# Twelve down-projections of layer 0 in f32, without halves

**Profiler page.** The page is one execution under the profiler, slowest core; times in us unless marked ns, Lnnn a source line. Parts: engine busy times, 40 slices in busy tenths (PEclk is TensorE's granted clock), DMA queues, the critical chain, the costliest instruction groups (busy, mean ns, idle before and its releaser), DMA issues.

```text
span 648.4 us, 19898 instructions
## 1 busy us (share of the span) xinstructions
PE 593.1 (91%) x7679; PEld 467.7 (72%) x7679; DVE 507.1 (78%) x1168; ACT 336.0 (52%) x627; POOL 115.6 (18%) x214
## 2 busy tenths in 40 slices
PE   6999999999779988989997799999987999999983
PEld 3647999975479988989996444444445898898983
DVE  6698999966799999998892785454667797969872
ACT  3542000014268888988882552223015897978872
POOL 2000000000153033323241100000002023333423
PEclk9999999998989999999998999999996999999998
DMA  9903000000679899999814770000014796969862
GB/s 296 346 1 132 4 2 4 2 4 2 212 295 337 325 326 309 341 331 316 318 20 92 273 278 1 0 1 1 0 50 153 255 323 204 357 195 331 261 188 37
DMA packets 33560, 112.19 MB, mean 173 GB/s; under 512 B 4945, under 2 KB 5537, under 8 KB 33329
## 3 DMA queue, kind: packets, MB, share of 16 engines
q1 hardware_dynamic: 28464, 105.10, 44.4%
q0 software_dynamic: 2640, 4.46, 4.8%
q10 hardware_dynamic: 2352, 1.23, 0.9%
HBM read 103.17 MB, written 7.60 MB: 171 GB/s over the span
## 4 chain that ended last, share of the span: by engine, by line
PE 65%; DVE 16%; issue 7%; ACT 6%; DMA 3%; POOL 1%; POOLq 0%; SPq 0%; ACTq 0%; DVEq 0%
PE pb L1958 12%; PE pb L1960 11%; PE pb L1959 11%; PE pb L2088 9%; DVE r_split L1260 7%; PE pb L2228 4%; ACT r_split L930 3%; PE pb L2081 3%; PE pb L2263 2%; PE pb L2082 2%; PE pb L2265 2%; PE pb L2264 2%; DMA r_stage<-in_chunks 2%; DVE r_work L1750 1%; DVE r_work L1675 1%
## 5 line engine op out<-in xcount | busy, mean ns | idle before, releaser
L1958 PE MATMUL pb<-r_work,r_split 128*128 128x144 f16 (+9 forms) x800 | 143.9, 223 | 16.5 <-DVE r_work L1763 5.1
L1260 DVE SCALAR_TENSOR_TENSOR r_split<-r_stage,r_split 128x1024 f16<-128x1024 f32 (+1 forms) x104 | 142.7, 1384 | 18.2 <-ACT r_split L930 17.2
L1960 PE MATMUL pb<-r_work,r_split 128*128 128x144 f16 (+9 forms) x800 | 143.9, 224 | 0.0
L1959 PE MATMUL pb<-r_work,r_split 128*128 128x144 f16 (+9 forms) x800 | 143.9, 223 | 0.0
L930 ACT ACTIVATE r_split<-r_stage 128x1024 f16<-128x1024 f32 (+1 forms) x104 | 121.7, 1188 | 16.3 <-PE pb L2265 13.0
L2263 PE MATMUL pb<-r_work,r_split 128*128 128x64 f16 (+9 forms) x544 | 99.0, 223 | 6.3 <-DVE r_work L1750 2.4
L2265 PE MATMUL pb<-r_work,r_split 128*128 128x64 f16 (+9 forms) x544 | 99.0, 223 | 0.0
L2264 PE MATMUL pb<-r_work,r_split 128*128 128x64 f16 (+9 forms) x544 | 99.0, 223 | 0.0
L1958 PEld LDWEIGHTS pb<-r_work,r_split 128*128 128x128 f16 x800 | 78.4, 99 | 21.1 <-issue 10.1
L2088 PE MATMUL pb<-r_work 128*128 128x256 f16 x512 | 84.4, 273 | 0.0
L2081 PE MATMUL pb<-r_work 128*128 128x64 f16 x512 | 83.9, 193 | 0.1
(11 more groups left out here) (303 smaller groups left out, 1234.0 us busy)
## 6 DMA issues: line engine op xcount, KB each, us to landing
r_stage<-in_chunks SPq DMA_DIRECT2D x72, 512.0 KB, 5.6
r_stage<-in_chunks SPq DMA_DIRECT2D x32, 768.0 KB, 5.6
r_gnn<-in_chunks SPq DMA_DIRECT2D x32, 768.0 KB, 6.8
r_gnn<-in_cheb_lin SPq DMA_DIRECT2D x3, 1024.0 KB, 8.5
r_split<-in_cheb_lin SPq DMA_DIRECT2D x3, 1024.0 KB, 15.0
x_dram<-x_sb SPq DMA_DIRECT2D x6, 256.0 KB, 10.2
out<-x_sb SPq DMA_DIRECT2D x6, 256.0 KB, 2.7
x_sb<-in_x SPq DMA_DIRECT2D x4, 256.0 KB, 3.4
```

What stands on the lines that cost most here:

```text
L1260: V.scalar_tensor_tensor(x.lo(g), x.stage(g), W_SCALE, x.hi(g), ALU.mult, ALU.subtract)\
L1958: MM(o, sh, mh, start=start, stop=False)
L1959: MM(o, sh, ml, start=False, stop=False)
L1960: return MM(o, sl, mh, start=False, stop=stop)
```

**Timings so far.**

| | before |
|---|---|
| median of 3 runs | 648.87 us |
| profiled execution, its own time | 650.2 us |
| its span | 648.4 us |
| TensorE matmul, busy | 593.1 us (91%) |
| VectorE, busy | 507.1 us (78%) |
| ScalarE, busy | 336.0 us (52%) |
| mean granted TensorE clock | 0.976 |

**Reference program.**

```python
tok_w = zeros((T, E)).at[arange(T)[:, None], sel].add(softmax(top_w))
def body(acc, params):                      # one expert
    Wgu, bgu, Wd, bd, w_e = params          # Wgu [512, 2048], Wd [1024, 512], f32
    gate, up = jnp.split(x @ Wgu + bgu, 2, axis=-1)
    act = (up + 1.0) * (gate * sigmoid(1.702 * gate))
    out = act @ Wd + bd
    return acc + out * w_e[:, None], None
```

**Change tried.** In six passes of layer 0 (p = 1 to 6) chunks 3 and 6 become "whole": only their 1024 gate and up columns are split, the activation goes in f32 to one of two buffers of its own, and the down-projection is one f32 matmul for each of the four output blocks, with weights read from the raw buffer. That buffer is loaded again only when TensorE has multiplied out of the chunk. Two steps split no chunk any more, so the lead of the split falls from four chunks to three and then to two. The diff also moves the branch of ScalarE and VectorE in the last pass from step 5 to step 6, moves the load of the value on which TensorE branches to the branch itself, computes GpSimd's row lists of the next pass before it waits for a scatter, and swaps the arms of its last branch.

```diff
-        FORK = 5
+        FORK = 6
+        WHOLE = frozenset(p * J + j for p in range(1, 7) for j in (3, 6))
+        PE_FORK = 7 * J + 5
...
+                self.whole_b = [view(r_work, 19 + 0.625 * b, m, F32) for b in range(2)]
...
-                    split = [1] * (self.chunks - ahead) + [0] * ahead
+                    skip = [1, 1, 1, 0, 1, 1, 1, 1]
+                    every = [1] * J
+                    split = every * 2 + skip + every + skip + every * 2 + [1, 1, 1, 1, 1, 1, 0, 0]
...
+            def halves(self, s):
+                if isinstance(s, int):
+                    return s + 1 - sum(w <= s for w in self.whole)
+                return s + (1 - len(self.whole))
+            def parts_split(self, ap, g):
+                return ap[:, 0:self.parts * K * P] if self.is_whole(g) else ap
...
                     sp.wait_ge(x.wlo, g - x.raws + 1)
+                    if x.is_whole(g - x.raws):
+                        sp.wait_ge(x.down, g - x.raws + 1)
...
-            def send_rows(f, e):
+            def send_rows(f, e, ahead=False):
...
+                if ahead:
+                    rows_of(f, e + 1)
                 pool.wait_ge(x.y_sent, x.sent(e))
...
-                nc.scalar.activation(x.hi(g), x.stage(g), ACT.Copy, scale=W_SCALE).then_inc(x.whi, 1)
+                nc.scalar.activation(x.parts_split(x.hi(g), g), x.parts_split(x.stage(g), g), ACT.Copy, scale=W_SCALE).then_inc(x.whi, 1)
...
             def act_hi(x, s, j, early, n):
+                if x.is_whole(s):
+                    return
...
-                V.scalar_tensor_tensor(x.lo(g), x.stage(g), W_SCALE, x.hi(g), ALU.mult, ALU.subtract)\
+                V.scalar_tensor_tensor(x.parts_split(x.lo(g), g), x.parts_split(x.stage(g), g), W_SCALE,
+                                       x.parts_split(x.hi(g), g), ALU.mult, ALU.subtract)\
...
             def act_lo(x, s, j, n):
-                dve.wait_ge(x.ahi, s + 1)
+                if x.is_whole(s):
+                    return
+                dve.wait_ge(x.ahi, x.halves(s))
...
                     dve.wait_ge(x.gate, s + 1)
-                    V.scalar_tensor_tensor(x.ac_b[b][:, 0:n], x.hid_bank(1, b, e), bias_at(x, e, J + j),
+                    if x.is_whole(s) and sorted(x.whole).index(s) > 1:
+                        dve.wait_ge(x.down, sorted(x.whole)[sorted(x.whole).index(s) - 2] + 1)
+                    ac = x.whole_act(s) if x.is_whole(s) else x.ac_b[b]
+                    V.scalar_tensor_tensor(ac[:, 0:n], x.hid_bank(1, b, e), bias_at(x, e, J + j),
...
             def out_of_hidden(x, e, j, first=False):
                 s = e * J + j
-                pe.wait_ge(x.ahi, s + 1)
-                pe.wait_ge(x.alo, s + 1)
+                if x.is_whole(s):
+                    pe.wait_ge(x.act, s + 1)
+                else:
+                    pe.wait_ge(x.ahi, x.halves(s))
+                    pe.wait_ge(x.alo, x.halves(s))
...
                 for d in range(K):
+                    if x.is_whole(s):
+                        last = MM(out_bank(d, n), x.out_w(x.stage(s), d), x.whole_act(s)[:, 0:n], start=False,
+                                  stop=j == J - 1, skip_group_check=True)
+                        continue
```

More of the change, by code:

```diff
@@ L390, in __init__ @@
                 self.chunks = self.base * J
+                self.whole = WHOLE if f == 0 else frozenset()
                 self.branch_at = FORK if f == 0 else J
+                self.pe_fork = PE_FORK if f == 0 else self.chunks
                 self.most = max([S] + [n for _, _, n in self.plan])
@@ L455, in __init__, with is_whole, whole_act @@
                     assert min(i + 2, self.chunks) <= done[i + 1] <= i + self.ring - 2
+            def is_whole(self, s):
+                return isinstance(s, int) and s in self.whole
+            def halves(self, s):
+                if isinstance(s, int):
+                    return s + 1 - sum(w <= s for w in self.whole)
+                return s + (1 - len(self.whole))
+            def whole_act(self, s):
+                return self.whole_b[sorted(self.whole).index(s) % 2]
+            def parts_split(self, ap, g):
+                return ap[:, 0:self.parts * K * P] if self.is_whole(g) else ap
             def planned(self, e):
@@ L854, in send_all @@
                 follow_order(f)
+                rows_of(f, 0)
                 for e in range(x.base - 2):
-                    rows_of(f, e)
-                    send_rows(f, e)
-                rows_of(f, x.base - 2)
+                    send_rows(f, e, True)
                 def more_sends():
@@ L875, in send_all @@
                     n = count_more(1, pool)
[L876 to L879, removed]
+                    with pool.If(n > 0):
                         send_rows(1, x.base - 2)
@@ L883, in send_all @@
                         send_last(last_i, x.tiles(None))
+                    with pool.Else():
+                        send_rows(1, x.base - 2)
+                        send_last(rows_i[:, x.base - 1, :], x.tiles(x.base - 1))
             inv_sqrt(1)
@@ L1065, in expert_step @@
                     if not (first and j < 2):
-                        act.wait_ge(x.alo, s - 1)
+                        act.wait_ge(x.alo, x.halves(s - 2))
                     nc.scalar.activation(x.ac_b[b][:, 0:n], x.hid_bank(0, b, e), ACT.Gelu, bias=bias_at(x, e, j),
@@ L1760, in expert_step @@
                     if not (first and j < 2):
-                        dve.wait_ge(x.alo, s - 1)
+                        dve.wait_ge(x.alo, x.halves(s - 2))
                     dve.wait_ge(x.gate, s + 1)
-                    V.scalar_tensor_tensor(x.ac_b[b][:, 0:n], x.hid_bank(1, b, e), bias_at(x, e, J + j),
+                    if x.is_whole(s) and sorted(x.whole).index(s) > 1:
+                        dve.wait_ge(x.down, sorted(x.whole)[sorted(x.whole).index(s) - 2] + 1)
+                    ac = x.whole_act(s) if x.is_whole(s) else x.ac_b[b]
+                    V.scalar_tensor_tensor(ac[:, 0:n], x.hid_bank(1, b, e), bias_at(x, e, J + j),
                                            x.gl_b[b][:, 0:n], ALU.add, ALU.mult).then_inc(x.act, 1)
@@ L2306, in experts, with steps @@
                 end = x.base - 1
[L2307 to L2311, removed]
+                def steps(lo, hi):
+                    for s in range(lo, hi):
+                        step(x, s // J, s % J, s // J % 2, s < J)
+                steps(0, x.pe_fork)
+                n = count_more(f, pe)
                 def body(e, par):
@@ L2345, in planned_end @@
                 def planned_end():
-                    for j in range(x.branch_at, J):
-                        step(x, end, j, end % 2)
+                    steps(x.pe_fork, x.chunks)
                     finish(end)
                 def more_end():
-                    for j in range(x.branch_at, J):
-                        step(x, end, j, end % 2)
+                    steps(x.pe_fork, x.chunks)
                     banks_read()
```

**After the run.** Slower: a run takes 2.4% more time than it did.

The change makes the kernel slower by 2.4%: 663.81 us (median of 4 runs, 663.23 to 664.30) against 648.72 us of the kernel before beside it (4 runs); the ratio is 1.0237, 95% interval 1.0209 to 1.0266.

A forecast was written before the change was run, and what follows sets the result against it. It took VectorE and TensorE, both near their limit in layer 0's experts, as the bound, with loads close. From 648.87 us, 5.0 us saved less 3.2 us added plus 1 us guessed gave 2.8 us off: 646.0 us, range 640.5 to 652.0.

The forecast's parts named there:

- the first pass as the worst place: The first pass with whole chunks, before the lead of the split has fallen, was said to have least slack.
- the strongest way to the other side: Layer 0: late loads into held raw buffers delay the gelu, 0.6 us a whole chunk, about 653 us; slower had 0.29.
- VectorE's saving: Layer 0's whole chunks: fewer split columns and no low half of the activation save 0.83 us each, 9.9 us for twelve.
- the half that was counted as time: With VectorE and TensorE both near their limit, 5.0 us of VectorE's saving was counted as time.
- TensorE's added work: Down-projection of whole chunks: four f32 matmuls (0.93 us) replace twelve f16 ones (0.66 us), 3.2 us more in all.
- The row of 32 f32 matmuls of 64 columns: Read as 3.7 us / 32 = 116 ns each, scaled by columns to 233 ns at the mean width of 129.
- The forecast by all its terms without the hold: Whole kernel: half of VectorE's saving less TensorE's added work, plus 1 us for small parts, gives 2.8 us off.
- a guess for the branch and the lists: The later branch and the lists computed ahead were to save 1 us, which no row carries.

**Why the prediction was wrong.**

**The main cause** of the 15 us is the raw buffer that a whole chunk holds until its down-projection. With the down columns in buffers of their own, and all else as in the change, the kernel took 648.43 us, as the kernel before (648.10 us); the hold and the plan of the split put into the kernel before, and nothing else, took 664.46 us, as the change (663.81 us). The plan is in both kernels, so the hold is what makes the difference: with it the loss is there, without it not.

**The step that failed** is the place of this mechanism in the sum. The prediction named it, in the right order of events and with the first pass as the worst place, but as the strongest way to the other side, at 0.6 us a whole chunk or 7.2 us in all; the sum itself counted no wait for loads. The hold cost 663.81 - 648.43 = 15.4 us, 1.3 us a chunk on average, and not evenly: 7.5 us came in the five steps behind the two whole chunks of pass 1 and 0.5 us in passes 5 and 6. The number to work from was in the rows: a landing of 5.6 us against the steps between the release and the split that needs the data. A whole chunk g is released after step g + 3, and chunk g + 8 goes to the same buffer; with four chunks of lead it is split at step g + 4, the very next. In the kernel before that split already waited for the same down-projection, since it writes the halves of chunk g again (12.2 us in 14 waits from 205 to 350 us), but its data had landed by then; in the change the landing comes on top. A step takes 2.6 us on average in the kernel before, and ScalarE stood for 4.46 us before the first such load and 2.88 us before the second. With the two idle steps of the plan moved ahead of the first release, which gives every late load two steps, the kernel took 655.36 us: less, but still 6.9 us above the kernel without the hold.

The prediction also counted only the load into the held buffer. The loads are issued in the order of the chunks, so the held one kept those behind it waiting: between 206.01 and 225.62 us the change issued no load at all, where the kernel before issued the four behind it from 210.05 us on. How much of the loss this order makes wasn't tried; a kernel that issues the loads into free buffers first would tell.

**What the stall drew behind it.** It is more than the wait itself. ScalarE stood 4.46 us before the load, VectorE and then TensorE behind it; TensorE stood for 3.33 us, until 232.75 us. From 231.7 us on the granted clock was at the lower of its two levels, 1.2 GHz, for 6.8 us:

```profile
232.75 0.23 PE L1996 MATMUL pb<-r_work,r_split 128*128 128x80 f16 x1 [3.33 <-DVE r_work L1801]
```

```profile
231.70:238.50 6.80, 5.07 (x50) 4.76 (x51) 3.73 (x6) 3.78 (x6) 1.34 (x5) 0.50 0.73 186
```

The four f32 matmuls that fell into it took 2.19 us, where four of the same form had taken 1.09 us 10 us earlier. By that ratio the 5.07 us in which TensorE was busy there are some 2.5 us more than the same work takes at the upper level, an estimate.

**VectorE's saving** (9.9 us of work taken away, half of it counted) was sized about right as work, but the half that was counted as time, 5.0 us, didn't show in the change. The split of 1024 columns took 1221 ns, as before (1220 ns), and VectorE's busy time fell by 7.3 us (507.1 to 499.8; the instructions overlap at their ends, so a sum of durations is more than that). But in passes 5 and 6, past the stalls, the change doesn't win back any of its delay against the kernel before (9.3 us at the gelu at the end of pass 4, 9.8 us at the end of pass 6). There TensorE bounds the step, in the change as before. The stretch from the gelu of step 44 to that of step 60, in the kernel before, in the change, and in the change with the down columns in buffers of their own:

```profile
299.65:341.99 42.34, 40.43 (x635) 39.97 (x633) 38.88 (x64) 34.20 (x60) 13.98 (x18) 1.00 0.58 193
```

```profile
309.34:351.98 42.64, 41.62 (x620) 41.05 (x618) 35.78 (x60) 33.88 (x57) 13.49 (x14) 1.00 0.85 303
```

```profile
301.19:343.82 42.63, 41.61 (x620) 41.04 (x618) 36.18 (x60) 33.48 (x56) 13.50 (x14) 1.00 0.67 230
```

VectorE's busy time falls from 38.88 to 35.78 us, TensorE's grows from 40.43 to 41.62 us, and the stretch from 42.34 to 42.64 us. Without the hold it is as long, so here it isn't the loads that keep VectorE's saving from showing.

**TensorE's added work** (0.27 us a chunk, 3.2 us in all) came out near in all, by a wrong reading. The row of 32 f32 matmuls of 64 columns was 16 matmuls: the trace records an f32 matmul twice (the 48 of the change stand as 96). And the time grows far less than the columns. TensorE's timeline after, for a chunk of 80 columns and one of 160, each with the next matmul:

```profile
257.63 1.06 PE L2302 MATMUL pb<-r_work,r_gnn 128*128 128x80 f32 x8
258.53 0.23 PE L1996 MATMUL pb<-r_work,r_split 128*128 128x144 f16 x1
```

```profile
343.42 1.31 PE L2302 MATMUL pb<-r_work,r_gnn 128*128 128x160 f32 x8
344.57 0.22 PE L1996 MATMUL pb<-r_work,r_split 128*128 128x120 f16 x1
```

Four of them hold TensorE for 0.90 us at 80 columns and 1.15 us at 160, to the start of the next. Twelve f16 matmuls of 160 columns took 0.83 us in the same trace (330.60 to 331.43) and twelve of 80 columns 0.43 us (227.60 to 228.03), so the price is 0.32 us a chunk at 160 columns and 0.47 us at 80, against the 0.27 us forecast for all; reckoned so for each of the six widths it is 4.0 us for twelve chunks, an estimate. The Trainium skill, in "FP8 and Floating Point Precision", section "TensorE Precision Notes", has true FP32 take four passes through the array; at 160 columns the trace agrees: 1.15 us / 4 = 288 ns against 69 ns for an f16 matmul, 4.2 times. At 80 columns it doesn't, with 225 against 36 ns, 6.3 times.

**The forecast by all its terms without the hold** was 2.8 us off, 1 us of it a guess for the branch and the lists. That guess had the wrong sign: these parts alone took 650.31 us, ratio 1.0036. The rest, 1.8 us, is what the runs suggest: without the hold the kernel took 648.43 us, 1.9 us less than with the small parts alone. The intervals of these two ratios touch (0.9984 to 1.0018 and 1.0017 to 1.0055), so the size is open.

**What stays open.** About 3 us of the loss come at step 61. TensorE's idle time at its branch was 4.1 us before and 6.3 us in the change; it was 5.8 and 6.3 us in the two other kernels that have both the f32 down-projection and the hold (the whole chunks with the branch and lists of before, and the idle steps moved ahead), and 3.2 to 4.0 us in the three that lack one of them (the branch and lists alone, the down columns in buffers of their own, the hold and the plan alone). Which engine's work lengthens it there wasn't tried. It isn't what decides the sum: with the hold and the plan alone, and a gap of 3.2 us, the time was the same, the loss up to pass 4 being larger by 3 us.

**What to carry to other kernels.**

Before a consumer reads a loaded buffer later than before, count the steps between the new release and the first use of the next load into that buffer, and set them against the landing time of the rows; fewer steps than the landing is a stall on every in-order engine behind it, however idle the memory. Where one queue issues the loads in order, look also at the loads behind the one that waits. A saving on one engine gave no time here where another of about the same busy time set the step. Where data has two readers with different last uses, give the late part a buffer of its own: here that took the loss of 15 us away (648.43 against 663.81 us).

**What the runs showed of the hardware.**

An f32 matmul with 128x128 weights is two records each of weight load and matmul in the trace (24 such matmuls stand as the 48 below); a record of its weight load takes 191 ns against 98 ns for f16. Its time grows less than the moving columns: 225 ns at 80 columns, 288 ns at 160. The weight loads of half of the change's whole chunks:

```profile
L2302 PEld LDWEIGHTS pb<-r_work,r_stage 128*128 128x128 f32 x48 | 6.2, 191 | 0.0
```

In the 20 us from 220 us on, in which TensorE stood for 3.33 us, the granted clock was 0.83, in the kernel before 1.00 over the same 20 us; so the loss is more than the wait alone.
